# Transformer block with conditioned norms: loads in another order, V with its bias, second conditioning in other banks, new orders of work

## The diff under test

Loads are issued in another order, the second norm's conditioning accumulates in the two dense banks, the bias of V is loaded on all partitions and added when V is copied (units 1 to 3), unit 0 keeps the bias on its output, and the splits of the outputs of units 1 and 2 go to GpSimd. Some semaphores are divided by half or unit. The orders of all five engines' queues from the start to unit 3 are written anew, and with them the banks that each step uses. Of these lists only the start and the end are shown.

```diff
-        ps_ada, ps_ada_t = banks[:, 6, 0:2 * P], banks[:, 7, 0:2 * P]
...
+        def ps_ada(n):
+            return (banks[:, 6, :] if n == 0 else dense[ADA_BANK[0]])[:, 0:2 * P]
+        def ps_ada_t(n):
+            return (banks[:, 7, :] if n == 0 else dense[ADA_BANK[1]])[:, 0:2 * P]
...
# TensorE: conditioned(n, i)
                 pe.wait_ge(cond_set, 2)
-                if n == 1:
-                    pe.wait_ge(norm_ready, 1)
-                    pe.wait_ge(v_ready, TT)
                 pe.wait_ge(ada_in[n][i], 16)
...
# TensorE: start()
+                conditioned(0, 0)
+                warm(1)
                 transpose_start(0)
                 transpose_start(1)
-                conditioned(0, 0)
-                warm(1)
                 transpose_start(2)
                 transpose_start(3)
-                warm(3)
                 conditioned(0, 1)
                 transpose_conditioned(0)
-                warm(2)
+                warm(1)
...
                 project(0, 0, 1, 0, range(2, 4))
+                pe.wait_ge(raw_done, 1)
+                project(0, 0, 2, 0)
+                pe.wait_ge(raw_done, 2)
+                project(0, 0, 3, 0, range(0, 3))
                 values(0, 0, 0, 0)
-                values(0, 0, 1, 0)
-                values(0, 0, 2, 0)
-                values(0, 0, 3, 0)
-                pe.wait_ge(raw_done, 1)
-                project(0, 0, 2, 0, range(0, 2))
+                values(0, 0, 1, 0, range(0, 1))
+                project(0, 0, 3, 0, range(3, 4))
+                values(0, 0, 1, 0, range(1, 2))
                 gather(0, 0)
...
# TensorE: end of unit_3(); the steps of the MLP after the last output projection
-                up(0, 0)
-                probs_v(3, 1, 7)
-                up(0, 1)
...
                 project_out(3, 1, 3)
+                up(0, 0)
+                up(0, 1)
...
# ScalarE: o_hi(u, half, g)
-                nc.scalar.activation(o_t[half][0][:, g, :], o32[:, g, :], ACT.Identity, bias=column("bv", 2 * half + g)).then_inc(o_hi_done, 1)
+                if u == 0:
+                    nc.scalar.activation(o_t[half][0][:, g, :], o32[:, g, :], ACT.Identity, bias=column("bv", 2 * half + g)).then_inc(o_hi_done[u], 1)
+                else:
+                    nc.scalar.activation(o_t[half][0][:, g, :], o32[:, g, :], ACT.Copy).then_inc(o_hi_done[u], 1)
...
# VectorE: v_copy(n, half, t)
+                if t == 0:
+                    dve.wait_ge(bv_in, 16)
-                nc.vector.tensor_copy(v[half][:, t, :], dense[V_BANK[n][t]][:, 0:HALF]).then_inc(v_ready, 1)
+                nc.vector.tensor_tensor(v[half][:, t, :], dense[V_BANK[n][t]][:, 0:HALF], v_bias[:, half * HALF:(half + 1) * HALF],
+                                        ALU.add).then_inc(v_ready, 1)
...
# GpSimd
+            def split_o(u, half, g):
+                pool.wait_ge(o_done, 2 * u + g + 1)
+                if due(4 * (u - 1)):
+                    pool.wait_ge(wo_done, 4 * (u - 1))
+                if u == 1:
+                    pool.wait_ge(ada_done, 2)
+                nc.gpsimd.tensor_copy(o_t[half][0][:, g, :], o32[:, g, :]).then_inc(o_hi_done[u], 1)
+                pool.wait_ge(o_hi_done[u], g + 1)
+                nc.gpsimd.tensor_tensor(o_t[half][1][:, g, :], o32[:, g, :], f32(o_t[half][0][:, g, :]),
+                                        ALU.subtract).then_inc(o_lo_done[u], 1)
...
# GpSimd: unit_1 and unit_2
+                weight_lo('wo', slice(0, 512), 7)
...
-                weight_lo('wo', slice(0, 512), 7)
+                split_o(1, 1, 0)
+                split_o(1, 1, 1)
...
+                split_o(2, 0, 0)
+                split_o(2, 0, 1)
...
# DMA queue of SyncE: start()
                 load_first(0)
+                load(mask8, 'mask', mask_in)
                 load(vecs, 'vecs', vecs_in)
-                load_first(2)
                 load_ada(0, 0)
                 load(ident, 'ident', ident_in)
+                load_first(2)
                 load_ada(0, 1)
-                load(mask8, 'mask', mask_in)
                 load_half('wq', 0)
                 load_half('wk', 0)
                 load_half('wv', 0)
+                load_half('wq', 1)
+                load_ln(1, 0)
+                load_half('wk', 1)
                 load(sin, 'sin', consts_in)
                 load(cos, 'cos', consts_in)
                 put_mask()
-                ones_rows(0)
-                load_half('wq', 1)
-                load_half('wk', 1)
                 load_half('wv', 1)
-                first_mask_row()
+                load_ln(1, 1)
                 load_weight('wo', slice(0, 512), w_in['wo', 0])
                 ones_rows(1)
+                ones_rows(0)
+                first_mask_row()
+                load_ada(1, 1)
+                load_ada(1, 0)
                 stack_start(0, 2)
                 stack_start(1, 2)
-                load_bias()
-                load_ada(1, 0)
-                load_ada(1, 1)
                 stack_start(0, 3)
+                load_v_bias()
                 stack_start(1, 3)
```

More of the change, by code:

```diff
@@ L530, in start @@
[L530 to L533, removed]
-                pe.wait_ge(raw_done, 4)
+                values(0, 0, 2, 0, range(2, 4))
+                pe.wait_ge(raw_done, 4)
+                project(1, 1, 0, 0, range(0, 1))
+                values(0, 0, 3, 0, range(0, 1))
+                project(1, 1, 0, 0, range(1, 2))
+                first_scores(0, 0, 7, 8, 9)
@@ L535, in start @@
+                project(1, 1, 0, 0, range(2, 4))
+                first_scores(0, 0, 10)
+                values(0, 0, 3, 0, range(1, 2))
+                first_scores(0, 0, 11, 12, 13, 14)
+                pe.wait_ge(ada_copied, 2)
                 project(1, 1, 1, 0, range(0, 1))
-                first_scores(0, 0, 14, 15)
-                project(1, 1, 1, 0, range(1, 4))
+                first_scores(0, 0, 15)
+                project(1, 1, 1, 0, range(1, 3))
                 pe.wait_ge(raw_done, 5)
@@ L547, in unit_0 @@
+                first_scores(0, 0, 19)
             def unit_0():
                 second_scores(0, 0, 0, (0, 1))
+                first_scores(0, 0, 20)
+                values(1, 1, 0, 0, range(3, 4))
                 pe.wait_ge(recip_t_done, 1)
-                values(1, 1, 1, 0, range(0, 2))
+                transpose_norm(1, 0)
+                second_scores(0, 0, 0, (2,))
                 first_scores(0, 0, 21)
-                second_scores(0, 0, 0, (2,))
-                values(1, 1, 1, 0, range(2, 4))
@@ L590, in unit_0 @@
[L590 to L602, removed]
@@ new lines, in unit_0 @@
+                pe.wait_ge(v_ready, 5)
+                transpose_conditioned(1)
+                second_scores(0, 0, 1, (0,))
+                first_scores(0, 0, 22)
+                probs_v(0, 0, 0)
+                first_scores(0, 0, 23)
+                second_scores(0, 0, 1, (1,))
+                first_scores(0, 0, 24)
+                pe.wait_ge(h32_done, 5)
+                project(1, 1, 2, 0, range(0, 1))
+                first_scores(0, 0, 25)
+                second_scores(0, 0, 1, (2,))
@@ new lines, in unit_0 @@
+                project(1, 1, 2, 0, range(1, 3))
+                first_scores(0, 0, 26, 27)
+                project(1, 1, 2, 0, range(3, 4))
+                pe.wait_ge(ada_sum_done, 2)
+                project(1, 1, 3, 0, range(0, 1))
+                first_scores(0, 0, 28)
+                second_scores(0, 0, 1, (3,))
+                first_scores(0, 0, 29)
+                second_scores(0, 0, 2, (0,))
+                first_scores(0, 0, 30)
+                project(1, 1, 3, 0, range(1, 4))
@@ new lines, in unit_0 @@
+                first_scores(0, 0, 31)
+                probs_v(0, 0, 1)
+                first_scores(1, 1, 0)
+                second_scores(0, 0, 2, (1,))
+                pe.wait_ge(raw_done, 7)
+                values(1, 1, 1, 0, range(0, 1))
+                second_scores(0, 0, 2, (2,))
+                first_scores(1, 1, 1, 2)
+                values(1, 1, 1, 0, range(1, 2))
+                second_scores(0, 0, 2, (3,))
+                values(1, 1, 1, 0, range(2, 4))
+                second_scores(0, 0, 3, (0,))
@@ new lines, in unit_0 @@
+                probs_v(0, 0, 2)
+                pe.wait_ge(raw_done, 8)
+                transpose_max(0, 0, 1)
+                pe.wait_ge(v_ready, 6)
+                values(1, 1, 2, 0, range(0, 1))
+                first_scores(1, 1, 3)
+                second_scores(0, 0, 3, (1,))
+                first_scores(1, 1, 4)
+                second_scores(0, 0, 3, (2,))
+                values(1, 1, 2, 0, range(1, 3))
+                first_scores(1, 1, 5)
+                values(1, 1, 2, 0, range(3, 4))
@@ new lines, in unit_0 @@
+                second_scores(0, 0, 3, (3,))
+                pe.wait_ge(max_lo_done, 2)
+                values(1, 1, 3, 0)
+                first_scores(1, 1, 6, 7)
+                second_scores(0, 0, 4, (0,))
```

(110 more changed lines are left out.)

1027 lines of the change are left out of this document (477 added, 550 removed).

## The computation

```python
residual = x                                     # per batch 512 x 512, f32
h = ada_norm(x, cond, ln1_g, ln1_b, ada1_w, ada1_b)
#   ada_norm: layer norm, times (1 + scale), plus shift; shift, scale = split(cond @ w + bw)
q, k, v = heads(h @ wq + bq), heads(h @ wk + bk), heads(h @ wv + bv)      # 16 heads of 32
q, k = rotary(q), rotary(k)
attn = softmax(where(mask, q @ k.T / sqrt(32), -inf))
x = residual + merge(attn @ v) @ wo + bo
h = ada_norm(x, cond, ln2_g, ln2_b, ada2_w, ada2_b)
out = x + gelu(h @ ff_w1 + ff_b1) @ ff_w2 + ff_b2                         # FF = 2048
```

## Where the time went without the edit

| what | us |
|---|---|
| time, median of 3 runs (lowest to highest) | 423.55 (423.41 to 425.99) |
| the profiled execution's own time | 426.31 |
| its span on the slowest core | 424.5 |
| spans of the eight cores | 418.9 to 424.5 |
| TensorE (PE) busy | 395.8 (93%) |
| VectorE (DVE) busy | 242.4 (57%) |
| ScalarE (ACT) busy | 251.3 (59%) |
| GpSimd (POOL) busy | 126.0 (30%) |

### Its profile

The page is one execution under the profiler, slowest core; times in us unless marked ns, Lnnn a source line. Parts: engine busy times, 40 slices in busy tenths (PEclk is TensorE's granted clock), DMA queues, the critical chain, the costliest instruction groups (busy, mean ns, idle before and its releaser), DMA issues.

```text
span 424.5 us, 5766 instructions; the slowest of 8 cores (418.9 to 424.5 us)
## 1 busy us (share of the span) xinstructions
PE 395.8 (93%) x1944; PEld 285.2 (67%) x1944; DVE 242.4 (57%) x462; ACT 251.3 (59%) x542; POOL 126.0 (30%) x125
## 2 busy tenths in 40 slices
PE   0889979898998999999999999999999999999995
PEld 0457548543666556667565688888888888888884
DVE  4366679789886888788999475473411221111112
ACT  1154688788998999889986575565433222222220
POOL 3002777275763448430162500030216000000000
PEclk9999999999999999999999999999999999999999
DMA  7971973533332334343345692000000020000002
GB/s 218 309 237 38 251 159 88 116 95 70 90 89 64 94 85 112 76 90 75 94 161 134 210 319 80 2 0 2 0 0 2 0 99 2 0 2 0 0 2 100
DMA packets 21785, 37.81 MB, mean 89 GB/s; under 512 B 3944, under 2 KB 7530, under 8 KB 21308
## 3 DMA queue, kind: packets, MB, share of 16 engines
q1 hardware_dynamic: 18556, 31.15, 27.5%
q10 hardware_dynamic: 3200, 6.29, 4.7%
HBM read 23.24 MB, written 2.17 MB: 60 GB/s over the span
## 4 chain that ended last, share of the span: by engine, by line
PE 70%; DMA 7%; DVE 6%; ACT 4%; SPq 4%; issue 4%; POOL 3%; DVEq 0%; POOLq 0%; ACTq 0%
PE banks L929 21%; PE banks L936 21%; PE banks L348 6%; PE banks L372 5%; PE banks L442 5%; PE banks L457 4%; PE banks L424 4%; DMA ada<-in_ada_w 3%; ACT banks L1021 2%; DMA ident<-in_ident 2%; DVE neg_max L1409 2%; SPq L1986 2%; SPq L1977 1%; ACT probs L1014 1%; DMA k_stack<-k_stack 1%
## 5 line engine op out<-in xcount | busy, mean ns | idle before, releaser
L1409 DVE TENSOR_REDUCE neg_max<-banks 128x1 f32<-128x512 f32 x128 | 83.4, 683 | 19.1 <-PE banks L424 18.6
L1021 ACT ACTIVATE banks<-banks,neg_max 128x512 f32<-128x512 f32 x128 | 86.3, 682 | 10.4 <-DVE neg_max L1409 9.5
L1762 DVE TENSOR_TENSOR act_t_lo<-act,act_t_hi 128x512 fp32r<-128x512 f32 x32 | 22.5, 704 | 113.8 <-ACT act_t_hi L1288 113.8
L1014 ACT ACTIVATE probs<-banks 128x512 f32<-128x512 f32 x128 | 73.4, 622 | 9.9 <-PE banks L442 6.4
L1280 ACT ACTIVATE act<-banks,vecs 128x512 f32<-128x512 f32 x32 | 22.1, 690 | 96.3 <-PE banks L929 95.1
L424 PE MATMUL banks<-k_stack,q_stack 97*128 97x512 f32 x128 | 50.1, 425 | 6.2 <-issue 4.0
L929 PE MATMUL banks<-h_t_hi,w_hi 128*128 128x512 f32 x128 | 50.3, 393 | 0.0
L929 PE MATMUL banks<-h_t_hi,w_lo 128*128 128x512 f32 x128 | 49.9, 390 | 0.0
L929 PE MATMUL banks<-h_t_lo,w_hi 128*128 128x512 f32 x128 | 49.8, 389 | 0.0
L936 PE MATMUL banks<-w_hi,act_t_lo 128*128 128x512 f32 x128 | 49.8, 389 | 0.0
L936 PE MATMUL banks<-w_hi,act_t_hi 128*128 128x512 f32 x128 | 49.8, 389 | 0.0
(11 more groups left out here) (138 smaller groups left out, 718.7 us busy)
## 6 DMA issues: line engine op xcount, KB each, us to landing
ada<-in_ada_w SPq DMA_DIRECT2D x4, 1024.0 KB, 10.6
w<-in_ff_w ACTq DMA_DIRECT2D x4, 1024.0 KB, 8.5
o<-recip_scratch SPq DMA_DIRECT2D x32, 64.0 KB, 2.1
w<-in_ff_w SPq DMA_DIRECT2D x2, 1024.0 KB, 11.4
out<-x_res SPq DMA_DIRECT2D x8, 256.0 KB, 2.1
q_stack<-part_hi SPq DMA_DIRECT2D x28, 64.0 KB, 2.0
k_stack<-part_hi SPq DMA_DIRECT2D x28, 64.0 KB, 2.0
q_stack<-q_stack SPq DMA_DIRECT2D x7, 256.0 KB, 3.0
```

The costliest lines, as they stand in the source:

```text
L1014: nc.scalar.activation(probs[:, s % 2, hh, :], second_bank(u, i)[0][:], ACT.Exp).then_inc(exp_done, 1)
L1021: nc.scalar.activation(first[i % 3][:], first[i % 3][:], ACT.Exp, bias=neg_max[:, half, i:i + 1], accum_out=sums[:, half, i:i + 1]).then_i ...
L1409: nc.vector.tensor_reduce(neg_max[:, half, i:i + 1], first[i % 3][:], AX_X, ALU.max, negate=True).then_inc(max_done, 1)
L1762: nc.vector.tensor_tensor(act_t[1][:, j % RING, :], act32[:, j % 2, :], f32(act_t[0][:, j % RING, :]), ALU.subtract).then_inc(act_lo_done, 1)
```

## A guess before measuring

The prediction took TensorE to set the time, with only its 28.7 us of idle time to win. It summed 423.5 - 1 (start) - 3 (idle from 50 to 150 us) + 1 (end of unit 3) = 420.5 us, range 415.5 to 425.5.

## Measured

Faster: a run takes 1.3% less time than it did.

| | before | after |
|---|---|---|
| time, median of 4 runs (lowest to highest), us | 424.77 (423.41 to 426.56) | 419.39 (418.89 to 420.26) |
| ratio of after to before, 95% interval | | 0.9869 (0.9827 to 0.9911) |
| span of the slowest core in the profile | 424.5 | 416.9 |
| TensorE busy / idle in that span | 395.8 / 28.7 | 393.5 / 23.4 |

What follows compares the result with a forecast made beforehand.

Steps and rivals of the forecast that it cites:

- TensorE sets the time, and only its idle time can be won: Whole kernel: TensorE is busy end to end after the loads, no matmul is removed; its idle time is 28.7 us.
- The start saves 1 us, since the identity is asked for earlier: Kernel start: TensorE's first 11.75 us wait for the identity; asking for it ahead of a 512 KB x block saves about 1 us.
- 3 of the 9.9 us come back: From 50 to 150 us: TensorE idles 9.9 us around the second conditioning; earlier weights, freed accumulators and filler return 3 us.
- The first values' products as filler: Between 50 and 150 us: spreading the first values' products fills TensorE's idle time, part of the estimated 3 us.
- freeing the accumulators from the wait on V: Second conditioning, 50 to 150 us: its accumulators no longer wait on V, part of the estimated 3 us.
- No other engine is the limit over a whole stage, so moving splits between them wins nothing: V bias on DVE and ACT, two units' splits to POOL: none of these engines limits a whole stage; only TensorE's idle counts.
- The end of unit 3 loses its filler, 1 us: End of unit 3: two MLP steps now come after the last output projection, costing about 1 us.
- The strongest risk: the 2 MB of conditioning weights ahead of the stacking transfers make a pause of 3 to 5 us, and 427 us: Before the first scores: weights delay the stacking transfers, holding TensorE 3 to 5 us; slower by over 1% had chance 0.17.

## Review

### Why the time fell by 1.3%, and where the prediction was right and wrong

The forecast was 420.5 us in a range of 415.5 to 425.5, from 423.5: 1 us from the start, 3 of the 9.9 us that TensorE idles between 50 and 150 us, less 1 us at the end of the last unit. Measured: 419.39 us, from 424.77. The direction and the range held, but 3 us of gain were forecast and 5.4 measured, and that the total fell 1.1 us from the forecast is in part luck: most terms were off, and the baseline, 423.55 over three runs, came out 1.2 us higher over four.

**The main cause.** Two parts of the change carry most of the gain, and of each it was shown by putting work back in the changed kernel, with nothing else moved. By the mean of the eight cores the profiled spans fell by 8.3 us.

- The start, 3.4 us of them: the first projection begins at 23.2 us, where it began at 26.7. With three warming products (matmuls whose result is not used) put back ahead of the first conditioning the kernel took 422.16 us against 419.17, 3.0 us more, and the first projection came 2.7 us later.
- The output splits of units 1 and 2 on GpSimd: the stretch from the 64th score of the first pass to the first down product of the MLP, in which they run, fell by 2.7 us, from 121.8 to 119.1 us. With the splits back on ScalarE and VectorE it took 122.0 us again, and the kernel 424.82 us against 420.46 (4.4 us more by these medians, 2.6 us by the mean over the cores). The eight instructions were put back at places of my choice, so the agreement of 122.0 with 121.8 us is good evidence, but not exact.

The rest is not traced to a step: 1.1 us between the first projection and the 64th score, 1.1 us in the MLP. The spacing of V's products of unit 1 matters, but no run shows that the change gained by it: with them put together in bunches the kernel took 3.7 us more (424.13 against 420.46), yet in the kernel before they were not bunched either. The stretch up to the 64th score, where they stand, was 100.9 us before, 99.8, 99.8 and 101.3 in three profiles of the changed kernel, and 104.1 with the bunches. The costs of undoing are not exact shares of one sum: the new start alone, in the old kernel, gave 1.1 us.

Step by step:

- *TensorE sets the time, and only its idle time can be won.* The first half is right, the second is not. Of the 7.6 us between the two slowest cores' profiled spans 5.3 are idle time; the other 2.3 us are a lower busy time (395.8 to 393.5 us) with the same 1944 products. By the mean of the cores the stretch from the first projection to the first down product fell by 3.8 us, and the idle time in it by 0.6 us only (7.4 to 6.8). In the trace a product of 0.39 us is followed by the next after 0.23 us, so a hold that is shorter than this overlap counts as busy time. That the rest of the 3.8 us were such holds is argued, not shown.
- *The start saves 1 us, since the identity is asked for earlier.* The size was wrong. The first projection began 3.0 us earlier by the median of the cores. I counted six warming products before and after and took them as unmoved; where they stand was what mattered. Three of them ran for 2.74 us ahead of a conditioning whose weights were already there, and behind it they fill a wait for the split rows. Undoing this move alone cost 3.0 us. The first wait itself shrank by 1.1 us on the slowest core (11.75 us for the identity, 10.64 us for the first conditioning's weights), about what was forecast.
- *3 of the 9.9 us come back.* On the slowest core 5.7 us came back, but that core was not typical: by the mean of the eight cores it was 2.4 of 6.7 us. The reasons given failed or stay open. The weights of the second conditioning did not come in time: the wait for them rose from 0.3 to 2.7 us, by core, to 1.2 to 4.5 us. The first values' products as filler did nothing measurable: with V's products of unit 0 put ahead of the first scores the kernel took 419.65 us against 420.46, since the wait for the same weights fell from 2.4 to 4.2 us to 0 to 1.4 us. What freeing the accumulators from the wait on V gave was not tried.
- *No other engine is the limit over a whole stage, so moving splits between them wins nothing.* This step failed. It was argued from busy shares over the whole span (ScalarE 59%). The profile before had a warning in its windows: ScalarE was busy for 46.62 and 46.94 of 50 us from 100 to 200 us. Beside a ScalarE at 94% a TensorE that looks busy is no proof that relief is worthless. The Trainium skill's page "Perfetto Trace Analysis", in "Identifying the Most-Contended Engine", says that occupancy is a fair measure for ScalarE of how close it is to its limit, and that for matmuls it is not, "because pipelined PE instructions look smaller in the trace"; these runs agree as far as ScalarE goes, since 2.6 us of work put back on it (and 2.8 us on VectorE) cost 2.6 us by the mean over the cores.
- *The end of unit 3 loses its filler, 1 us.* Not so. From 200 to 250 us TensorE idled 0.23 us before and 0.11 us after.
- *The strongest risk: the 2 MB of conditioning weights ahead of the stacking transfers make a pause of 3 to 5 us, and 427 us.* A pause of that size came on two of the eight cores, but for the weights themselves and not for the stacking transfers, for which TensorE shows no wait on the slowest core before 79 us. (The 12.58 us on which the risk was modelled are a load's time from issue to landing; on that core TensorE idled 0.80 and 0.61 us for the two halves of the weights.) The total did not reach 427 us, because the gains around it were larger. The pause seems to have been paid in full all the same: within the profiled execution the two cores that waited 4.07 and 4.5 us took 416.9 and 415.8 us, and the six that waited 1.2 to 2.0 us took 410.7 to 413.8 us, about 4 us less. That compares cores and is no experiment, but three more profiles on the third chip (of the changed kernel, with V in bunches, with the splits back) have the same tendency, with more scatter; on the second chip, where no core waited over 2.3 us, it is faint. With the weights asked for even earlier, ahead of the mask's row, the kernel took 423.93 us against 419.17, and the first score waited 3.9 us for that row. The Trainium skill's page "DMA: Bandwidth & Descriptors", in "Queues, rings and completion order", says that each DMA engine consumes a row's descriptors in ring order; the 16.22 us from issue to landing of a 16 KB row behind 3 MB fit that.

What stays open: what an order that removes the 4.07 us wait would win, since the run meant to remove it put another wait in its place; and the 2.2 us of the mean gain named above. That the kernel before took 3 us longer on the second chip, and the changed kernel the same time, holds for the slowest core only: by the mean over the cores both took 1.1 to 1.3 us longer there.

### What to carry to other kernels

Ask for each stage, not for the span, which engine is near its limit: there, half a microsecond of work moved off that engine can be worth as much as half a microsecond of TensorE, even where TensorE shows few gaps. Matmuls that wait for nothing are best cut up and laid between those that feed the slower engines, unless a wait for something else follows anyway; a bunch of them keeps TensorE busy and starves the others, and the bill comes in the microseconds around it. Look at all cores: the slowest core sets the time, but its idle time need not be typical; here the two slowest were those that waited longest for one load. Warming products belong into waits that exist, behind the last step that can already run.

### What the runs showed of the hardware

During the idle time of 4.07 us (42.68 to 46.75 us) the granted clock fell to its lower level (0.50 of 2.4 GHz, that is 1.2 GHz) and was still there from 50 to 52 us, though TensorE had worked again since 46.75 us. Windows of 2 us of the changed kernel's slowest core:

```profile
42.00:44.00 2.00, 0.68 (x4) 0.43 (x4) 1.65 (x4) 1.99 (x5) 0.88 (x2) 1.00 0.81 207
44.00:46.00 2.00, 0.00 (x0) 0.00 (x0) 1.24 (x2) 0.87 (x4) 2.00 (x2) 0.80 0.55 139
46.00:48.00 2.00, 1.25 (x13) 0.68 (x17) 0.00 (x0) 0.00 (x0) 1.84 (x4) 0.50 0.50 124
48.00:50.00 2.00, 2.00 (x24) 0.90 (x16) 0.00 (x0) 0.00 (x0) 0.51 (x1) 0.50 0.33 86
50.00:52.00 2.00, 2.00 (x10) 1.49 (x7) 0.69 (x1) 0.13 (x1) 0.00 (x0) 0.50 0.05 11
52.00:54.00 2.00, 2.00 (x14) 1.82 (x13) 1.62 (x3) 1.72 (x5) 0.09 (x1) 0.99 0.00 0
```

The 32 conditioning products that followed took 3.64 us together. In the kernel before, which idled 0.80 and 0.61 us ahead of its two halves, 16 of them took 1.07 us, so the lower clock added 3.64 - 2 x 1.07 = 1.5 us there.
